# An FFN output layer in three f32r matmuls of high and low parts instead of f32 matmuls

## The edit

The output layer's weights and the mixed activations are each split into a high part in f32r and a low part (value minus high part), and each f32 product becomes three f32r products: high by high, low by high, high by low (`mm3`). ScalarE makes the high part of each mix (`middle_high`), POOL the low part (`middle_low`). The mixes stand in a ring of three, `ff_out` comes four units behind `ff_first` instead of two, and a mix now waits for the low part of the unit three before, not for `ff_out`. The weights are loaded earlier, into two of the five scan buffers that are free until scan 3, and split in the prologue, by ScalarE and POOL. All order tables hold new numbers (one of them is shown).

```diff
-    24.667, 26.5,
+    9.333, 9.667,
...
-        w_out = sb("w_out", [P, FB, D])
+        w_out_h = sb("w_out_h", [P, FB, D], F32R)
+        w_out_l = sb("w_out_l", [P, FB, D], F32R)
 
         hw_t = sb("hw_t", [HR + 1, T])
         yres = sb("yres", [P, 2, KD, T])
@@ -265,7 +272,9 @@
         mhl = sb("mhl", [P, TT, 2], F32R)
         rl = sb("rl", [P, TT])
         lr = sb("lr", [RANKL, T], F32R)
-        mid = sb("mid", [P, 2, T])
+        mid = sb("mid", [P, 3, T])
+        mid_h = sb("mid_h", [P, 3, T], F32R)
+        mid_l = sb("mid_l", [P, 3, T], F32R)
         aring = sb("aring", [P, 2, T])
         pring = sb("pring", [P, 2, T])
         x_pre = sb("x_pre", [P, KD, T])
@@ -291,7 +300,8 @@
         w_in_t = cut(xflat, KD * D, KD, D)
         dt_bc_r = cut(xflat, 2 * KD * D, KD, 2 * D)
         w_v_t, w_o = cut(xflat, 4 * KD * D, KD, D), cut(xflat, 5 * KD * D, KD, D)
-        dflat = mid[:, :, :].rearrange("p a t -> p (a t)")
+        w_out_r = cut(hst[:, 3:5, :, :].rearrange("p a e t -> p (a e t)"), 0, FB, D)
+        dflat = mid[:, 0:2, :].rearrange("p a t -> p (a t)")
         w_bc_r, a_m = cut(dflat, D, KD, P), cut(dflat, 2 * D, KD, P)
         ones = dflat[:, 3 * D:3 * D + P]
         a_neg = cut(dflat, 3 * D + P, KD, N)
@@ -320,7 +330,8 @@
         dt_rows = nc.dram_tensor("dt_rows", (2, D, T), F32, kind="Internal").ap()
 
 
-        ld_x = sem("ld_x")
+        ld_x, ld_out = sem("ld_x"), sem("ld_out")
+        mid_hi, mid_lo = sem("mid_hi"), sem("mid_lo")
         dt_kept = [sem(f"dt_kept{i}") for i in range(KD)]
         dt_in = [sem(f"dt_in{i}") for i in range(SLOTS)]
         ld_pre, ld_cat, ld_att, ld_ffn = sem("ld_pre"), sem("ld_cat"), sem("ld_att"), sem("ld_ffn")
@@ -489,6 +500,7 @@
                              (b_dt, a["b_dt"])):
                 sp.dma_start(dst, src).then_inc(ld_pre, 16)
             load_x(0)
+            sp.dma_start(w_out_r, rows(a["w_out_t"])).then_inc(ld_out, 16)
             for dst, src in ((w_cat[:], rows(a["w_cat"])), (w_up[:], a["w_up"]),
                              (r_bias[:], a["r_bias"]), (tie[:], a["tie"])):
                 sp.dma_start(dst, src).then_inc(ld_cat, 16)
@@ -497,7 +509,7 @@
                 sp.dma_start(dst, src).then_inc(ld_att, 16)
             for dst, src in ((w_i_r, rows(a["w_i_t"])), (lora_a, a["lora_a"]), (lora_b, a["lora_b"]),
                              (pick_cols, a["pick_cols"]), (expert_of, a["expert_of"]),
-                             (top_i[:], a["top_i"]), (top_v[:], a["top_v"]), (w_out[:], rows(a["w_out_t"]))):
+                             (top_i[:], a["top_i"]), (top_v[:], a["top_v"])):
                 sp.dma_start(dst, src).then_inc(ld_ffn, 16)
 
             def keep_dt(g, j):
@@ -604,6 +616,12 @@
                 pool.wait_ge(ln_rstd[m], q + 1)
                 pool.tensor_tensor(nbias[:, m, 0:n], nmean[:, m, 0:n], rstd[:, m, 0:n], ALU.mult).then_inc(ln_nb[m], 1)
 
+            def middle_low(r, u):
+                k = units(r) + u
+                pool.wait_ge(mid_hi, k + 1)
+                pool.tensor_tensor(mid_l[:, k % 3, :], mid[:, k % 3, :], mid_h[:, k % 3, :].bitcast(F32),
+                                   ALU.subtract).then_inc(mid_lo, 1)
+
             def norm_power_last(g):
                 pool.wait_ge(lf_ve, g + 1)
                 n = tiles(g)
@@ -620,6 +638,8 @@
             pool.wait_ge(qk_ones, 2)
             pool.memset(k_st[96:98, :].bitcast(F32), 1.0).then_inc(qk_ones, 1)
             pool.wait_ge(qk_ones, 3)
+            pool.wait_ge(w_hi, 1)
+            pool.tensor_tensor(w_out_l[:], w_out_r, w_out_h[:].bitcast(F32), ALU.subtract).then_inc(w_lo, 1)
             pre_ux(0)
 
             def scans():
@@ -631,11 +651,11 @@
             def weights():
                 at = iter(POOL_WEIGHTS)
                 yield next(at)
-                pool.wait_ge(w_hi, 1)
+                pool.wait_ge(w_hi, 2)
                 pool.tensor_tensor(w_i_l[:], w_i_r, w_i_h[:].bitcast(F32), ALU.subtract).then_inc(w_lo, 1)
                 yield next(at)
                 pool.wait_ge(pw_zd, 1)
-                pool.wait_ge(w_lo, 1)
+                pool.wait_ge(w_lo, 2)
                 pool.memset(vc[:, :, D:D + 1], 1.0).then_inc(pc_ready, 1)
 
             def pre():
@@ -657,6 +677,9 @@
                                    ALU.add).then_inc(x2b_ok, 1)
                 yield next(at)
                 norm_power(r, 2)
+                for u in range(2 * tiles(r)):
+                    yield next(at)
+                    middle_low(r, u)
                 yield next(at)
                 norm_power_last(r)
 
@@ -676,6 +699,8 @@
             copy(dt_bc_r[:, :, 0:D], gb[:, 0, :].rearrange("p (k n) -> p k n", k=KD)).then_inc(aw_dt, 1)
             act.wait_ge(pw_b, 1)
             copy(b_row[:], gb[0:33, 4, 0:D]).then_inc(aw_b, 1)
+            act.wait_ge(ld_out, 16)
+            copy(w_out_h[:], w_out_r).then_inc(w_hi, 1)
             act.wait_ge(pw_pre, 1)
             copy(w_pre[:, 0, :], gb[:, 1, :]).then_inc(aw_pre, 1)
             act.wait_ge(pw_a, 1)
@@ -793,6 +818,13 @@
                 act.wait_ge(z0_ps, k + 1)
                 nc.scalar.activation(aring[:, k % 2, :], att(k % 2), ACT.Relu, scale=absv[:, 0:1]).then_inc(a0_ok, 1)
 
+            def middle_high(r, j):
+                k = units(r) + j
+                act.wait_ge(mid_ok, k + 1)
+                if k >= 3:
+                    act.wait_ge(mid_used, k - 2)
+                copy(mid_h[:, k % 3, :], mid[:, k % 3, :]).then_inc(mid_hi, 1)
+
             def relu_second(r, j):
                 k = units(r) + j
                 act.wait_ge(zd_ps, k + 1)
@@ -877,13 +909,16 @@
                     act.wait_ge(zd_ps, units(r))
                 copy(lr[:, 0:cols(r)], att(2)[0:RANKL, 0:cols(r)]).then_inc(l_hi, 1)
                 n = 2 * tiles(r)
-                for j in range(n + 1):
+                for j in range(n + 2):
                     if j < n:
                         yield next(at)
                         relu_first(r, j)
-                    if j >= 1:
+                    if 1 <= j <= n:
                         yield next(at)
                         relu_second(r, j - 1)
+                    if j >= 2:
+                        yield next(at)
+                        middle_high(r, j - 2)
                 yield next(at)
                 normalize_last(r)
                 store(r)
@@ -1151,7 +1186,7 @@
                 if u == 0:
                     pe.wait_ge(xt_hi[1], KD * (r + 1))
                     pe.wait_ge(xt_lo[1], KD * (r + 1))
-                    pe.wait_ge(w_lo, 1)
+                    pe.wait_ge(w_lo, 2)
                 for e, m in enumerate(ms):
                     cols, out = slice(m * P, (m + 1) * P), att(k % 2)[:, e * D:(e + 1) * D]
                     for kk in range(KD):
@@ -1172,15 +1207,17 @@
 
             def ff_out(r, u):
                 k, ts, ms = unit_of(r, u)
-                pe.wait_ge(mid_ok, k + 1)
+                pe.wait_ge(mid_hi, k + 1)
+                pe.wait_ge(mid_lo, k + 1)
+                pe.wait_ge(w_lo, 2)
                 if u == FB // 2:
                     pe.wait_ge(lf_r, START[r] // 2 + 1)
                 for e, m in enumerate(ms):
                     for t in range(2):
-                        mm = nc.tensor.matmul(att(2)[:, t * D:(t + 1) * D],
-                                              mid[:, k % 2, e * D + t * P:e * D + (t + 1) * P],
-                                              w_out[:, m, :], start=(ms[0] == 0 and e == 0 and t == 0),
-                                              stop=(ms[1] == FB - 1 and e == 1), skip_group_check=True)
+                        at = slice(e * D + t * P, e * D + (t + 1) * P)
+                        mm = mm3(att(2)[:, t * D:(t + 1) * D], mid_h[:, k % 3, at], mid_l[:, k % 3, at],
+                                 w_out_h[:, m, :], w_out_l[:, m, :], ms[0] == 0 and e == 0 and t == 0,
+                                 ms[1] == FB - 1 and e == 1, True)
                 mm.then_inc(mid_used, 1)
 
             pe.wait_ge(consts, 13)
@@ -1206,7 +1243,7 @@
                 yield next(at)
                 pe.wait_ge(vw_sel, 1)
                 pe.wait_ge(ld_att, 6 * 16)
-                pe.wait_ge(ld_ffn, 8 * 16)
+                pe.wait_ge(ld_ffn, 7 * 16)
                 pe.wait_ge(c_cp, 1)
                 for k in range(KD):
                     nc.tensor.matmul(gb[:, 3, 0:D], bv_rep[:, k, :], w_o[:, k, :], start=(k == 0), stop=False)
@@ -1299,16 +1336,16 @@
                 xt_transpose(r, 2, x13(r))
                 yield next(at)
                 low_rank(r)
-                for j in range(n + 2):
+                for j in range(n + 4):
                     if j < n:
                         yield next(at)
                         ff_first(r, j)
                     if 1 <= j <= n:
                         yield next(at)
                         ff_second(r, j - 1)
-                    if j >= 2:
+                    if j >= 4:
```

(39 more changed lines are left out.)

## The program it belongs to

```python
def _expert_ffn(h, wi_w, wo_w, A, Bm):
    inter = jnp.einsum('bsd,fd->bsf', h, wi_w)
    lora = jnp.einsum('bsr,fr->bsf', jnp.einsum('bsd,rd->bsr', h, A), Bm)
    inter = jax.nn.relu(inter + lora)
    return jnp.einsum('bsf,df->bsd', inter, wo_w)          # the output layer
out = jnp.zeros_like(hidden_states)
for k in range(top_k_values.shape[0]):                      # 2 experts
    A = jnp.take(lora_As, top_k_indices[k], axis=0)
    Bm = jnp.take(lora_Bs, top_k_indices[k], axis=0)
    out = out + top_k_values[k] * _expert_ffn(hidden_states, wi_w, wo_w, A, Bm)
...
x = _layernorm(x + _L0_attn_ref(x, ...))    # scan over 2048 steps, 256 x 16 states
x = _layernorm(x + _L0_ffn_ref(x, ...))     # 6 routed experts of rank 16
x = _layernorm(x + _L1_attn_ref(x, ...))    # causal attention
x = _layernorm(x + _L1_ffn_ref(x, ...))     # D = 256, FF = 1024
```

## The kernel as it stood

| | |
|---|---|
| time before, median of 3 | 859.21 us (857.61 to 859.36) |
| profiled execution, its own time | 855.0 us |
| its span | 853.1 us |
| TensorE matmul busy | 750.4 us (88%) |
| VectorE busy | 603.2 us (71%) |
| ScalarE busy | 457.0 us (54%) |
| POOL busy | 405.3 us (48%) |

### One profiled run, no edit

How to read it: one execution, slowest core, us unless ns; L and a number is a source line. 1 busy time by engine, 2 the same in 40 slices (tenths; PEclk the granted TensorE clock), 3 DMA queues, 4 the chain that set the end, 5 groups by cost and what they waited for, 6 DMA issues and landing times.

```text
span 853.1 us, 11054 instructions
## 1 busy us (share of the span) xinstructions
PE 750.4 (88%) x3862; PEld 529.5 (62%) x3862; DVE 603.2 (71%) x1074; ACT 457.0 (54%) x780; POOL 405.3 (48%) x326
## 2 busy tenths in 40 slices
PE   5767567779989899999999999999999997999685
PEld 2322143457747666676757777766786887878574
DVE  1668787899799969888976888999974533371122
ACT  1464545485637665749636576577564344423232
POOL 3375767685737285656556476458632020001000
PEclk9879688989999999999999999999999998999798
DMA  7855743644635454446333554535310000000000
GB/s 205 232 136 136 207 130 108 184 136 130 157 82 144 115 161 124 124 114 185 102 86 100 166 144 124 152 99 163 111 49 2 0 2 25 1 1 26 0 1 25
DMA packets 53339, 89.29 MB, mean 105 GB/s; under 512 B 6738, under 2 KB 14020, under 8 KB 53284
## 3 DMA queue, kind: packets, MB, share of 16 engines
q1 hardware_dynamic: 49060, 84.40, 35.6%
q10 hardware_dynamic: 4224, 4.19, 1.5%
HBM read 79.73 MB, written 8.85 MB: 104 GB/s over the span
## 4 chain that ended last, share of the span: by engine, by line
PE 59%; DVE 13%; ACT 8%; POOL 7%; issue 6%; DMA 5%; SPq 1%; ACTq 0%; POOLq 0%; DVEq 0%
PE gb L1180 11%; PE gb L1127 10%; POOL hst L589 5%; PE pb L931 4%; DVE hst L1395 4%; PE gb L900 4%; PE ys L985 4%; DMA bar<-dt_rows 4%; PE gb L902 3%; PE gb L901 3%; PE gb L1054 2%; PE gb L1040 2%; ACT rows_tm L734 2%; PE gb L1107 2%; PE gb L1082 2%
## 5 line engine op out<-in xcount | busy, mean ns | idle before, releaser
L589 POOL TENSOR_TENSOR hst<-hst,c_rep 128x1024 f32<-128x1024 f32 x128 | 302.5, 2366 | 33.2 <-DVE hst L1395 24.8
L1395 DVE TENSOR_TENSOR_SCAN hst<-bar,state,ib 128x512 f32<-128x512 f32 x192 | 232.2, 1262 | 12.9 <-ACT bar L725 10.6
L725 ACT ACTIVATE bar<-bar,a_nl 128x512 f32<-128x512 f32 x256 | 169.9, 715 | 35.1 <-DMA bar<-dt_rows 35.0
L1127 PE MATMUL gb<-vc,pring 128*128 128x257 f32 x544 | 130.0, 382 | 2.6 <-DVE rows_tm L1518 1.8
L1180 PE MATMUL gb<-w_out,mid 128*128 128x256 f32 x512 | 121.4, 382 | 0.0
L603 POOL TENSOR_TENSOR rstd<-veps,mhalf 128x4 f32<-128x4 f32 x24 | 24.3, 1012 | 183.7 <-DVE veps L1420 183.7
L1127 PEld LDWEIGHTS gb<-vc,pring 128*128 128x128 f32 x544 | 98.5, 190 | 15.9 <-issue 3.0
L1180 PEld LDWEIGHTS gb<-w_out,mid 128*128 128x128 f32 x512 | 93.7, 190 | 13.8 <-DVE mid L1527 1.7
L794 ACT ACTIVATE aring<-gb,absv 128x512 f32<-128x512 f32 x64 | 43.6, 684 | 87.5 <-PE gb L902 87.3
L1527 DVE SCALAR_TENSOR_TENSOR mid<-aring,sgn,gb 128x512 f32<-128x512 f32 x64 | 47.2, 740 | 57.0 <-ACT gb L799 42.1
L1395 DVE TENSOR_TENSOR_SCAN hst<-bar,ib 128x512 f32<-128x512 f32 x64 | 73.6, 1202 | 18.8 <-ACT bar L725 15.1
(11 more groups left out here) (201 smaller groups left out, 1164.9 us busy)
## 6 DMA issues: line engine op xcount, KB each, us to landing
bar<-dt_rows SPq DMA_DIRECT2D x256, 256.0 KB, 3.7
x_pre<-in_x SPq DMA_DIRECT2D x8, 512.0 KB, 4.8
dt_rows<-sp_a SPq DMA_DIRECT2D x16, 256.0 KB, 3.6
out_x<-rows_tm ACTq DMA_DIRECT2D x8, 512.0 KB, 2.9
b_sb<-bc_rows SPq DMA_DIRECT2D x7, 256.0 KB, 5.8
c_rep<-bc_rows SPq DMA_DIRECT2D x7, 256.0 KB, 6.2
vc<-in_w_i_t SPq DMA_DIRECT2D x1, 1024.0 KB, 5.2
w_out<-in_w_out_t SPq DMA_DIRECT2D x1, 1024.0 KB, 7.9
```

What stands on the lines that cost most here:

```text
L589: pool.tensor_tensor(h, h, c_rep[:, g % 2, 0:w].unsqueeze(1).to_broadcast([P, 2, w]), ALU.mult).then_inc(pr_ok, 1)
L725: nc.scalar.activation(h, h, ACT.Exp, scale=a_nl[:, w:w + 1]).then_inc(bar_ok, 1)
L1127: mm = nc.tensor.matmul(att(ql)[:, 0:D + 1], pring[:, k % 2, e * D + ql * P:e * D + (ql + 1) * P], vc[:, key_at(r, kt), :], start=(kt == 0 ...
L1395: V.tensor_tensor_scan(hst[:, k % RING, e, 0:cols(g)], bar[:, (g * TILES + o) % SLOTS, 0:cols(g)], ib[:, 0:cols(g)], 0.0 if starts(g) else ...
```

## On the chip

New time over old: 1.0172, so slower.

The changed kernel takes 873.73 us (865.38 to 877.95, 4 runs) against 859.29 us (857.61 to 859.39): ratio 1.0172, 95% interval 1.0136 to 1.0209. It is 14 us slower, where 21 us less was forecast.

The account below looks back on a forecast made before the run. TensorE was taken to bound the middle. Of 31 us saved, 4 us (last chunk), 2 us (end) and 2 us (prologue) come off, leaving about 23 us; nine tenths kept, 21 us, gives 838 us, range 828 to 850 us.

Parts of the forecast that it names:

- TensorE bounds the middle: Middle of the run: TensorE is the bound, busy 98.34 of 100 us beside 84.46 us on VectorE.
- The price of an f32 matmul, 1.89 us / 8 = 0.236 us: Output layer: eight f32 matmuls take 1.89 us, twelve f32r ones 1.40 us; 0.49 us saved per unit, 31 us in all.
- In the last chunk the loop of matmul, ReLU, ReLU, mix sets the period, so nothing is gained: Last chunk's eight units: the loop sets their period, so shorter output matmuls give nothing back; takes 4 us off the saving.
- The end, 2 us more for a copy and a subtraction: Very last unit: its output matmuls also wait for a ScalarE copy and a POOL subtraction, costing 2 us more.
- The weights' split in the prologue, 2 us: Prologue: splitting the output weights was put at a cost of 2 us.
- The split work fits into idle time: 64 POOL subtractions (some 76 us) and 64 ScalarE copies (some 38 us) were claimed to fit into idle time.
- Nine tenths of the rest are kept, because VectorE and the fixed orders take little: Whole kernel: VectorE's little room and waits from fixed orders leave nine tenths of about 23 us, a 21 us gain.
- The rival, POOL's subtractions delay the scan products, 864 us: Scan chain becomes the bound through POOL's 76 us of subtractions and the prologue's weight split: about 864 us; chance of slower 0.07.

## Afterwards

### Why the prediction was wrong

**The main cause.** The new schedule: the new order tables together with output matmuls that come four units behind the input layer instead of two. With the output layer left in f32, no copies or subtractions on the mixes and a ring of five mixes, the new schedule alone took the kernel from 857.3 to 885.9 us (ratio 1.034, interval 1.0292 to 1.0388), at the same TensorE work. What it adds is mostly idle time of TensorE, 21.7 of the 28.3 us between the profiled spans. The cheaper matmuls take 16.7 us of that back (869.1 us). The copies and subtractions bring it to 873.7 us, and this last 4.6 us is not clear of noise. In the old schedule the cheaper matmuls alone gave 853.1 us. So with f32r matmuls the schedule costs 16 us, with f32 ones 28.6 us, and what the change saved in the old schedule, 4.2 us in the medians, is smaller than either.

Step by step:

- **TensorE bounds the middle: held in part.** From 400 to 500 us it was busy for 98.34 of 100 us before and 95.86 after, and VectorE's share fell from 84.46 to 80.53 us. But from 300 to 400 us it fell from 98.86 to 91.18 us with VectorE at 83.62 us, so there no engine was full (POOL had 70.97 us, ScalarE 63.47 us). From 500 to 600 us VectorE comes to the front, with 96.19 us beside TensorE's 94.29 us (before: 91.24 and 97.57 us).
- **The price of an f32 matmul, 1.89 us / 8 = 0.236 us: mis-sized.** The 1.89 us of a row of eight run to the end of the last one, and a single one is shown with 0.38 us. The pitch, the time from one start to the next, is (1.89 - 0.38)/7 = 0.216 us. The f32r output matmuls follow each other every (850.03 - 848.71)/11 = 0.120 us. A unit goes from 1.73 to 1.44 us and saves 0.29 us, not 0.49 us: 19 us in 64 units, not 31 us. Counted as if all of it ran at 2.4 GHz, the traces show 17.6 us less TensorE work for the change, and 14.4 us with the matmuls exchanged in the old orders. The page on FP8 and Floating Point Precision of the Trainium skill (TensorE Precision Notes) says "True FP32: 4 passes through PE array". The trace agrees: an f32 product is two instructions, 2 x 0.216 = 0.432 us for 256 columns, which at 2.4 GHz is 4.05 cycles a column.
- **In the last chunk the loop of matmul, ReLU, ReLU, mix sets the period, so nothing is gained: held.** At full clock a unit takes 3.84 us before (mixes at 819.52 and 823.36 us) and after (850.00 and 853.84 us), and TensorE's wait for the mix grew from 0.20 to 0.50 us. What was missed is that the same loop acts in the other chunks too. With the matmuls alone exchanged, the waits for the mix grew from 5.6 to 11.5 us, those ahead of the last chunk from 2.7 to 6.7 us, and all idle time by 8.3 us. So 14.4 us of saved work brought 8.3 us in the profiled executions (853.1 to 844.8 us), and 4.2 us in the medians.
- **The end, 2 us more for a copy and a subtraction: the number by luck, the mechanism wrong.** Between its last mix and the last residual sum VectorE waited 2.18 us for the output matmuls before and 4.85 us after, 2.7 us more. But without any copy or subtraction it waited 4.85 us as well. What it waits for are the output matmuls of the units left over by the distance of four: with a distance of two and f32r matmuls the wait was 1.96 us.
- **The weights' split in the prologue, 2 us: not seen.** The first chunk's scans ended at 93.8 us instead of 93.2 us, and at 92.1 us in the kernel without split work on the mixes, which still splits the weights.
- **The split work fits into idle time: held.** POOL's 64 subtractions took 82.3 us and ScalarE's copies 40.3 us. Without the subtractions the kernel took 873.9 us, without both 869.1 us, against 873.7 us with both. POOL's product took 2370 ns after and 2366 ns before, and VectorE's scan 1262 ns both times, so they did not slow each other.
- **Nine tenths of the rest are kept, because VectorE and the fixed orders take little: the step that failed.** The prediction took 2 us off for both together, and gave the new tables and the distance of four no price of their own. The new schedule cost 28.6 us with f32 matmuls and 16 us with f32r ones. The distance of four, put into the old orders with f32r matmuls and no split work, took the kernel from 853.1 to 878.6 us (the ring of five, the place of the first residual sum and the weights' split moved with it; the first chunk's scans ended only 1.3 us later). Two parts of it are seen: at the end of the last chunk the left-over output matmuls cost 2.9 us, and ahead of that chunk TensorE waited 14.8 us for the mix instead of 6.7 us. Under a distance of four the new tables are better than the old ones, by 9.5 us without the split work (878.6 to 869.1 us) and by 17 us with it (891.1 to 873.7 us), but the rest stays.
- **The clock was left out.** The mean granted clock fell from 0.950 to 0.931; that is 2 x (1 - 0.931) x 874.8 = 121 us at 1.2 GHz instead of 85 us. Half of the busy time in those stretches is about what the clock took: 29.0 us before and 43.7 us after, 14.7 us more. It is an upper bound, as the f32r matmuls start every 0.213 us at 1.2 GHz and every 0.120 us at 2.4 GHz. The page TensorE: Matmul & The Clock Gate of the Trainium skill (Terms) puts the penalty at the throttled time times (1 - K/N), where K of N clock pulses are let through and half rate is 4/8. As an estimate by that rule, (121 - 85)/2 = 18 us, and the trace agrees in size, a little below, since TensorE is idle for part of these stretches.
- **The rival, POOL's subtractions delay the scan products, 864 us:** the right side, the wrong mechanism. The scans did end later, at 658.6 instead of 646.5 us, but without any split work they still ended at 655.9 us.

What stays open: which positions in the new tables cost the time, and whether tables exist in which a distance of four is as good as two. Moving the output matmuls back to two units within the new tables made the f32 kernel 14 us slower (885.9 to 899.9 us), so the two parts are not additive. A search could start at the third chunk's scans: in kernels without split work they ended at 237.1 and 239.0 us with the old tables and a distance of two and of four, and at 254.1 us or later with the new tables. The loss to the clock goes with idle time only loosely: with the same idle time (127.3 and 127.6 us) it was 43.7 us in the changed kernel and 36.5 us in the one without split work. No run changed the clock alone, so its share as a cause of its own is bookkeeping and not shown.

### What to carry to other kernels

Take a matmul's price from the pitch between starts, or from a long row less the length of its last one, and not from a row's length divided by its count: here that alone turned a saving of 19 us into one of 31 us. In a kernel whose engines run fixed, interleaved orders close to saturation, the schedule is part of the price of every change: here a longer pipeline distance, meant only to hide new latency, with the order tables made for it, cost more than the cheaper arithmetic gave. Before adopting such a change, measure the new schedule with the old arithmetic and the new arithmetic with the old schedule. A number that comes out right at one place, like the 2 us at the end here, says little until a run takes its supposed cause away.

### What the runs showed of the hardware that was not expected

The same changed program, with the same orders, took 865.4, 870.8, 876.7 and 877.95 us at mean granted clocks of 0.947, 0.937, 0.931 and 0.932, while 24 runs of the kernel before stayed within 854.5 and 860.6 us at 0.939 to 0.950. In these four runs a spread of 12.6 us goes with the clock. It is not so in every kernel: the changed one without POOL's subtractions stayed within 872.9 and 874.7 us at 0.930 to 0.936.

POOL's 82 us of extra busy time cost nothing in the new tables (873.9 us without the subtractions, 873.7 us with them) and 12 us where they were put between the entries of the old ones (879.0 against 891.1 us), with the same 64 subtractions.
